# Weight fetches of the first stages issued behind progress of TensorE, in an eight-layer kernel on eight cores

## The chip, the cores and the metric

The kernel runs on the 8 NeuronCores of one Trainium2 chip, four on each of two dies. Each core has TensorE (PE), VectorE (DVE), ScalarE (ACT), GpSimd (POOL) and SyncE (SP); SP does no arithmetic here, it only issues DMAs. The cores exchange nothing: each runs one program of 10,783 instructions on its own data. The metric is the device time of the slowest core in microseconds. The kernel before takes 713.84 us, the median of two runs (710.88 and 716.80).

## The reference, cut to what matters

The input is four sequences of 512 tokens with 256 channels. Eight blocks follow one another, each of the form `x = x + block(layernorm(x))`:

```
ssm -> ffn -> local attention -> ffn -> latent attention -> modulated -> shared-key attention -> modulated
```

Three of them matter for the change. The state-space block projects x to 512 channels, takes a causal convolution of four taps, a SiLU, a softplus step size per head and a diagonal scan over the tokens, gates the result and projects it back. The feed-forward block (ffn) turns its input by a Walsh-Hadamard transform with signs, then

```
x_up   = x @ W_up.T   * scale ;  x_gate = x @ W_gate.T * scale
x      = fwht(silu(x_gate) * x_up * sign) @ W_down.T * scale
```

with 1024 inner channels. The local attention block needs query, key, value and memory projections. Everything is float32.

## The kernel before, in words

Two cores share one sequence. Each core carries all 512 tokens through the first seven blocks and only its own half through the last, so that every core loads all weights, some 14 MB, from HBM. A block's 512 tokens are treated as two halves of 256 (`s` = 0, 1), and channels lie on the 128 partitions.

The order of the work is a list, `PLAN`, written by `make_plan`. Its entries are stages such as `("nT", 1, 0)`, the transposed input of layer 1 for half 0, or `("hid", 1, 0, j)`, two of the eight 128-channel groups of layer 1's inner activations. Every engine walks the same list and runs its own part of each stage; semaphores tie them. `filled` of a PSUM bank is the semaphore that PE raises when the bank holds the result of a stage.

The beginning runs so. PE transposes both halves of the input (`nT` 0,0 and 0,1), and then the stage `ssm` follows (`ssm`, from about line 1120). In it PE computes the convolution input (`ssm_in`), the gates (`ssm_gate`) and the step sizes (`dt_w`), and between them it folds the Hadamard matrix into the up and gate weights of the ffn: eight calls of `fold_wide`, each two products of `had` with a 512-column piece of `stage_ug` (2 MB in all). The first of them, `fold_wide(0)`, comes after the fourth gate. ACT writes each result into `up_w[0]` or `gate_w[0]`. DVE does the taps, the four scans (L1568) and the two gating operations behind each scan (L1571, L1573), whose results `comb` the products `to_out` (L1181) need.

The down weights of the ffn take another way. POOL waits for `stage_down` (1 MB, semaphore `down_in`) and adds and subtracts in three passes of four operations each between two buffers (`prepare`, through the helper at L1829). POOL runs every operation alone and in order; behind `prepare` stand the power functions for the rstd of layer 1 (L1829, `rstd`), without which DVE cannot normalise (L1275), and PE cannot start `nT` 1,0. PE's `fold_down` (L1107) waits for the last of the three passes and stands just before `nT` 1,0.

After that PE runs `hid` 1,0,0 to 1,0,3, `hid` 1,1,0, `down` 1,0, `hid` 1,1,1, `hid` 1,1,2, then `nT` 2,0, `wo_a`, and the projections of the local attention. `wo_a` on PE needs `wo_in`, on DVE also `mod_in`. The projections need `first_in`. Their results are split into three bfloat16 parts and spread over partitions by DMAs `stacks<-part` (L767) on SP's queue and for a few on POOL's; the attention of layer 2 starts when these have landed. `resident` holds constants that are first used in layer 4 (by DVE and PE in the stage `c`) and later.

SP issues all weight fetches at the top of its program, before it walks the list. Each `dma_start` goes on one hardware queue in this order: x half 0, ident, x half 1, ssm_in, four small vectors, ssm_gate, down_in, had and signs, fold_in, late_in (spread, ssm_out), ff_scale, first_in, wo_in, mod_in, resident. None of them waits for a semaphore. `ff_scale` is written as 2048 elements of four bytes each, and DVE needs it at the end of the stage `ssm` (L1576).

Of the kernel before, what the change touches and what calls it, by code (L numbers as in the profile page):

```python
# [399 lines left out]
HIDS = {stage[1:]: n for n, stage in enumerate([x for x in PLAN if x[0] == "hid"])}  # L400
# [32 lines left out]
def build(nc, d, out, values):  # L433

    with ExitStack() as ctx:
        def sb(name, shape, dt=F32):
            return ctx.enter_context(nc.sbuf_tensor(name, shape, dt))

        def signal(name):
            return Signal(ctx.enter_context(nc.semaphore(name)), values.setdefault(name, {}))  # L440

        def bank(name, shape):
            t = ctx.enter_context(nc.psum_tensor(name, shape, F32))
            return Bank(t, signal(name + "_filled"), signal(name + "_act"), signal(name + "_dve"))

        def cut(region, at, shape):

            n = 1
            for k in shape[1:]:
                n *= k  # L450
            v = region[0:shape[0], at:at + n]
            if len(shape) == 3:
                v = v.rearrange("p (a b) -> p a b", a=shape[1])
            elif len(shape) == 4:
                v = v.rearrange("p (a b c) -> p a b c", a=shape[1], b=shape[2])
            return v, at + n
# [26 lines left out]
        mod_ln = sb("mod_ln", [P, 2, DK])  # L483
# [3 lines left out]
        up_w, gate_w, down_w = [], [], []  # L487
# [42 lines left out]
        nT = sb("nT", [P, DK, T])  # L530
# [51 lines left out]
        stage_down, at = cut(k_all, at, [P, FJ, D])  # L582
# [5 lines left out]
        score = [bank(f"score{i}", [P, 2, T]) for i in range(2)]  # L588
# [4 lines left out]
        def fold_bank(n):  # L593
            return (single[0], pv)[n % 2]
# [11 lines left out]
        down_in = signal("down_in")  # L606
        wo_in = signal("wo_in")
        mod_in = signal("mod_in")
# [50 lines left out]
        def ring(*key):  # L659
            return single[RING[key]]  # L660
# [119 lines left out]
        with nc.Block() as block:  # L780
# [1168 lines left out]
            def _(sp):  # L1949
                def fetch(sig, key, pairs):  # L1950
                    for dst, src in pairs:
                        sp.dma_start(dst, src).then_inc(*sig.next(key, 16))
# [9 lines left out]
                def whole(pairs):  # L1962
                    return [(dst[tuple(slice(None) for _ in dst.shape)], d[name]) for dst, name in pairs]
# [4 lines left out]
                fetch(ssm_w_in, "all", whole([(ssm_in, "ssm_in")]))  # L1968
                fetch(vec_in, "vec", whole([(ssm_vec, "ssm_vec"), (conv_w, "conv_w"), (dt_w, "dt_w"), (dt_b, "dt_b")]))
                fetch(ssm_gate_in, "all", whole([(ssm_gate, "ssm_gate")]))  # L1970
                fetch(down_in, "all", whole([(stage_down, "ff_down")]))
                fetch(sign_in, "all", whole([(had, "had"), (ff_sign, "ff_sign"), (mem_w, "mem_w")])
                      + [(ff_out[:, :], d["ff_out"][:, 0, :])])
                fetch(fold_in, "all", whole([(stage_ug, "ff_ug")]))
                fetch(late_in, "all", whole([(spread, "spread"), (ssm_out, "ssm_out")]))
                sp.dma_start(ff_scale[:, :, :], d["ff_scale"][0:1, :, :].rearrange("o w (j p) -> p (o w) j", p=P),
                             allow_slow_non_contiguous=True).then_inc(*scale_in.next("all", 16))
                fetch(first_in, "all", whole([(loc_q, "loc_q"), (loc_kv, "loc_kv"), (loc_mem, "loc_mem")]))
                fetch(wo_in, "all", whole([(stage_wo, "mod_o"), (mod_a, "mod_a")]))
                fetch(mod_in, "all", whole([(mod_ln, "mod_ln"), (gate_w[1], "mod_in"), (up_w[1], "mod_up"), (down_w[1], "mod_down")]))  # L1980
                fetch(resident, "all", whole([(ident_b, "ident_b"), (causal, "causal"), (own_mask, "own_mask"), (own_w, "own_w"),
                                              (lat_c, "lat_c"), (lat_cb, "lat_cb"), (lat_rot, "lat_rot"), (lat_d, "lat_d"),
                                              (lat_db, "lat_db"), (lat_o, "lat_o")]))
# [159 lines left out]
```

## Time and profile before

| | us |
|---|---|
| median of two runs | 713.84 |
| the profiled execution | 714.83 |
| its span, slowest core (core 5) | 713.0 |
| span of the other cores | 697.9 to 710.7 |
| PE busy | 632.7 (89%) |
| DVE busy | 412.5 (58%) |
| ACT busy | 283.2 (40%) |
| POOL busy | 151.5 (21%) |
| first slices of 17.8 us: GB/s moved | 253, 249, 113, 0, 1 |

The span runs from the first to the last instruction of the slowest core; the profiled execution took 1.8 us more than it. Busy times overlap, so they do not add up to the span. The granted clock of PE is a share of 2.4 GHz; its mean over core 5 is 0.893, over core 6, the fastest, 0.914. The DMA share of a stretch is the mean busy share of the core's 16 DMA engines.

### The profile page before, as it was taken

To read this page: it belongs to the slowest core of one execution; us is meant where nothing else is said; L and a number is where in the kernel's file an instruction comes from. 1 tells how busy PE (TensorE), PEld (TensorE's weight loads), DVE (VectorE), ACT (ScalarE), POOL (GpSimd) and SP (SyncE) were. 2 spreads that over 40 slices of the span, in tenths; PEclk is the share of its full clock that TensorE was granted. 3 is DMA by queue.
4 is the path that set the end of the run, shared out by engine and by line. 5 is a ranking of instruction groups with operands and counts; after the bars stand their busy time and mean duration, and the time that the engine had idled before them with its cause. 6 is when DMAs were issued, how large, how long until landed. Compare 5 with 4: busy or idle time off the path is not lost.

```text
span 713.0 us, 10783 instructions; the slowest of 8 cores (697.9 to 713.0 us)
## 1 busy us (share of the span) xinstructions
PE 632.7 (89%) x4003; PEld 374.5 (53%) x4003; DVE 412.5 (58%) x899; ACT 283.2 (40%) x462; POOL 151.5 (21%) x231
## 2 busy tenths in 40 slices
PE   8989997599999999958999689999996999876988
PEld 5346885034444468823445357834774344452566
DVE  2766547589888534547883443383533887564332
ACT  2742122055677731211756143127110176631630
POOL 4605013011754610021112021021001111321100
PEclk9899999579999999965999789889987599995998
DMA  8830005224100000474114304100301300074000
GB/s 253 249 113 0 1 12 66 24 38 83 32 3 2 2 1 1 55 80 74 32 33 51 39 4 62 27 2 3 67 1 31 37 2 2 1 98 37 3 1 15
DMA packets 28803, 29.16 MB, mean 41 GB/s; under 512 B 8456, under 2 KB 25352, under 8 KB 28112
## 3 DMA queue, kind: packets, MB, share of 16 engines
q1 hardware_dynamic: 27680, 25.98, 20.4%
q0 software_dynamic: 1072, 2.49, 2.4%
q8 instruction: 32, 0.52, 0.3%
q14 instruction: 19, 0.16, 0.1%
HBM read 13.97 MB, written 0.26 MB: 20 GB/s over the span
## 4 chain that ended last, share of the span: by engine, by line
PE 71%; DVE 14%; DMA 5%; ACT 4%; issue 3%; POOL 2%; SPq 2%; DVEq 0%; ACTq 0%; POOLq 0%
PE score L786 11%; PE pv L1005 10%; PE row L786 9%; PE score L981 9%; PE row L917 7%; PE score L1067 7%; PE row L1089 7%; DVE peaks L1403 6%; DMA stacks<-part 3%; PE row L1016 2%; DMA stacks<-peak_part 2%; PE row L795 1%; PE pv L786 1%; PE row L952 1%; DVE early_peaks L1416 1%
## 5 line engine op out<-in xcount | busy, mean ns | idle before, releaser
L1403 DVE TENSOR_REDUCE peaks<-row 128x1 f32<-128x512 f32 (+3 forms) x336 | 192.5, 620 | 58.1 <-PE row L917 34.1
L1664 ACT ACTIVATE probs<-score 128x1024 f32<-128x1024 f32 (+1 forms) x168 | 165.1, 984 | 76.0 <-PE score L981 54.2
L917 PE MATMUL row<-stacks 96*128 96x512 bf16 (+3 forms) x336 | 116.6, 412 | 25.2 <-DMA stacks<-part 15.2
L981 PE MATMUL score<-stacks 99*128 99x256 bf16 (+1 forms) x672 | 109.3, 277 | 4.6 <-DMA stacks<-peak_part 4.0
L1005 PE MATMUL pv<-probs,values 128*17 128x256 f32 (+1 forms) x1344 | 103.5, 380 | 6.3 <-ACT oT L1686 4.4
L981 PEld LDWEIGHTS score<-stacks 99*128 99x128 bf16 x672 | 60.7, 100 | 52.0 <-issue 38.2
L1829 POOL TENSOR_TENSOR peak_rest<-peak_rest,peak_part 8x128 f32<-8x128 f32 (+1 forms) x44 | 18.3, 417 | 237.1 <-ACT peak_rest L1678 236.4
L917 PEld LDWEIGHTS row<-stacks 96*128 96x128 bf16 x336 | 34.9, 104 | 61.3 <-DVE peaks L1403 33.8
L786 PE MATMUL score<-nT,wide 128*128 128x256 f32 x240 | 62.7, 410 | 4.2 <-DVE exact L1308 2.6
L1829 POOL TENSOR_TENSOR rstd<-veps,minus_half 128x1 f32<-128x1 f32 (+2 forms) x22 | 16.0, 729 | 224.0 <-DVE veps L1244 223.7
L786 PEld LDWEIGHTS score<-nT,wide 128*128 128x128 f32 x240 | 48.4, 206 | 13.6 <-issue 6.6
L1005 PEld LDWEIGHTS pv<-probs,values 128*17 128x17 f32 x1344 | 22.4, 95 | 62.1 <-issue 37.1
L1464 DVE SCALAR_TENSOR_TENSOR silu_g<-silu_g,score 128x512 f32<-128x512 f32 x28 | 19.2, 687 | 60.0 <-ACT silu_g L1698 30.2
L1089 PE MATMUL row<-wide,stacks 128*128 128x256 f32 x224 | 51.3, 388 | 0.8 <-issue 0.8
L1677 ACT ACTIVATE peak_part<-row 8x128 bf16<-8x128 f32 (+1 forms) x44 | 11.7, 266 | 92.6 <-PE row L952 92.3
L1067 PE MATMUL score<-nT,wide 128*128 128x256 f32 x192 | 47.6, 393 | 0.0
L1089 PEld LDWEIGHTS row<-wide,stacks 128*128 128x128 f32 x224 | 43.3, 195 | 7.2 <-issue 1.2
L1427 DVE RECIPROCAL recip<-row 128x8 f32<-128x8 f32 x44 | 8.8, 199 | 58.5 <-PE row L1016 58.5
L1067 PEld LDWEIGHTS score<-nT,wide 128*128 128x128 f32 x192 | 38.0, 198 | 5.7
L1698 ACT ACTIVATE silu_g<-score,ff_scale 128x256 f32<-128x256 f32 x32 | 13.4, 471 | 58.7 <-PE score L1067 58.7
L786 PE MATMUL row<-nT,small 128*128 128x256 f32 (+1 forms) x96 | 25.8, 418 | 0.9 <-ACT nT L1600 0.9
L1600 ACT ACTIVATE nT<-row 128x512 f32<-128x512 f32 x16 | 9.5, 596 | 40.7 <-PE row L795 40.7
(199 smaller groups left out, 793.1 us busy)
## 6 DMA issues: line engine op xcount, KB each, us to landing
stacks<-part SPq DMA_DIRECT2D x75, 128.0 KB
stacks<-in_ff_ug SPq DMA_DIRECT2D x1, 2048.0 KB, 13.5
stacks<-peak_part SPq DMA_DIRECT2D x120, 2.0 KB
stacks<-part POOLq DMA_DIRECT2D x15, 128.0 KB, 4.8
stacks<-part SPq DMA_DIRECT2D x19, 64.0 KB
stacks<-in_ff_down SPq DMA_DIRECT2D x1, 1024.0 KB, 9.1
wide<-in_mod_in SPq DMA_DIRECT2D x1, 1024.0 KB, 8.1
wide<-in_mod_up SPq DMA_DIRECT2D x1, 1024.0 KB, 10.8
```

What stands on the lines that cost most here:

```text
L786: last = nc.tensor.matmul(dst, w, v, start=i == 0, stop=i == len(pairs) - 1)
L917: last = nc.tensor.matmul(b.t[:, 0:keys - k0], query(m, STACK, t), keys_of(l)[0:STACK, head_of_keys(kind, h), k0:keys], start=True, stop=k ...
L981: last = nc.tensor.matmul(dst, keys_of(l)[0:STACK + 3, head_of_keys(kind, h), kt * P:kt * P + P], src, start=True, stop=not masked)
L1005: last = nc.tensor.matmul(b.t[32 * c:32 * c + VW, q0:H], values_at(l)[:, kt, hk, :], probs[:, n % 2, c, q0:], start=kt == 0, stop=kt == la ...
L1016: last = nc.tensor.transpose(b.t[:, t * P:t * P + P], oT[:, q % 2, t * P:t * P + P], ident[:, :])
L1067: last = nc.tensor.matmul(b.t[:, 0, ts], gate_w[i][:, k, o], src[:, k, cols], start=k == 0 and (kind != "modulated" or c == 0), stop=kind ...
L1089: last = nc.tensor.matmul(b.t[:, 0:D], hidden[s][:, j, t * P:t * P + P], down_w[i][:, j, :], start=j == 0, stop=j == FJ - 1)
L1403: ins = nc.vector.tensor_reduce(peak_of(m, t), b.t[:, 0:keys], AX.X, ALU.max, negate=True)
L1464: link(nc.vector.scalar_tensor_tensor(gate, gate, 1.0, b.t[:, 0, :], ALU.add, ALU.mult))
L1664: nc.scalar.activation(probs[:, n % 2, :, q0:], b.t[:, :, :].rearrange("p a (b t) -> p (a b) t", b=2)[:, :, q0:], ACT.Exp, scale=(8.0 if M ...
L1698: last = nc.scalar.activation(silu_g[:, n % 2, ts], b.t[:, 0, ts], ACT.Tanh, scale=ff_scale[:, 1, 2 * j + c:2 * j + c + 1])
L1829: op(*args, **more).then_inc(*sig.next(key))
```

## The change

SP issues the same transfers, of the same bytes into the same tiles, in another order and behind waits. `fold_in` (2 MB) and `late_in` wait for the second transpose of layer 0. `down_in` (1 MB) moves from before the signs to behind them all and waits, with `ff_scale` after it, for the first `fold_wide`. `first_in` and `wo_in` wait for `hid` 1,0,0. The three large parts of `mod_in` are issued one at a time behind `hid` 1,0,1 to 1,0,3, and `resident` behind `hid` 1,1,0. No other engine's program changes.

```diff
                 fetch(ssm_gate_in, "all", whole([(ssm_gate, "ssm_gate")]))
-                fetch(down_in, "all", whole([(stage_down, "ff_down")]))
                 fetch(sign_in, "all", whole([(had, "had"), (ff_sign, "ff_sign"), (mem_w, "mem_w")])
                       + [(ff_out[:, :], d["ff_out"][:, 0, :])])
+                sp.wait_ge(*ring("nT", 0, 1).filled.at(("nT", 0, 1)))
                 fetch(fold_in, "all", whole([(stage_ug, "ff_ug")]))
                 fetch(late_in, "all", whole([(spread, "spread"), (ssm_out, "ssm_out")]))
+                sp.wait_ge(*fold_bank(0).filled.at(("fold", 0)))
+                fetch(down_in, "all", whole([(stage_down, "ff_down")]))
                 sp.dma_start(ff_scale[:, :, :], d["ff_scale"][0:1, :, :].rearrange("o w (j p) -> p (o w) j", p=P),
                              allow_slow_non_contiguous=True).then_inc(*scale_in.next("all", 16))
+
+                def hidden_made(l, s, j):
+                    sp.wait_ge(*score[HIDS[l, s, j] % 2].filled.at(("hid", l, s, j)))
+
+                hidden_made(1, 0, 0)
                 fetch(first_in, "all", whole([(loc_q, "loc_q"), (loc_kv, "loc_kv"), (loc_mem, "loc_mem")]))
                 fetch(wo_in, "all", whole([(stage_wo, "mod_o"), (mod_a, "mod_a")]))
-                fetch(mod_in, "all", whole([(mod_ln, "mod_ln"), (gate_w[1], "mod_in"), (up_w[1], "mod_up"), (down_w[1], "mod_down")]))
+                for j, pairs in enumerate(([(mod_ln, "mod_ln"), (gate_w[1], "mod_in")], [(up_w[1], "mod_up")], [(down_w[1], "mod_down")])):
+                    hidden_made(1, 0, j + 1)
+                    fetch(mod_in, "all", whole(pairs))
+                hidden_made(1, 1, 0)
                 fetch(resident, "all", whole([(ident_b, "ident_b"), (causal, "causal"), (own_mask, "own_mask"), (own_w, "own_w"),
```

## Rows read from the trace of the kernel before

**Rows 1.** Page, part 4: engines on the chain that ended last, shares of the span.

```profile
PE 71%; DVE 14%; DMA 5%; ACT 4%; issue 3%; POOL 2%; SPq 2%; DVEq 0%; ACTq 0%; POOLq 0%
```

**Rows 2.** Stretches: us, busy of PE, PEld, DVE, ACT, POOL, clock, DMA share, GB/s.

```profile
20.00:30.00 10.00, 10.00 (x19) 2.27 (x18) 6.72 (x11) 7.88 (x12) 9.45 (x8) 0.81 0.80 200
60.00:100.00 40.00, 38.90 (x178) 31.78 (x178) 21.38 (x51) 8.82 (x19) 11.56 (x11) 1.00 0.00 1
440.00:460.00 20.00, 20.00 (x86) 16.74 (x85) 8.48 (x14) 4.02 (x7) 1.31 (x2) 0.86 0.40 53
690.00:710.00 20.00, 20.00 (x85) 16.76 (x83) 5.93 (x9) 2.13 (x4) 0.00 (x0) 0.86 0.02 7
```

**Rows 3.** Chain in order of time, 0 to 150 us: start, length, what.

```profile
9.53 0.79 PE row L795 x4
...
32.19 2.10 PE row L786 x4
...
54.83 3.45 PE score L1181 x16
...
61.72 1.72 PE row L1107 x4
...
66.75 1.73 PE score L1067 x8
...
82.72 1.73 PE score L1067 x8
...
122.39 10.64 DMA stacks<-part
```

**Rows 4.** SP's issues in order of time: start us, us to issue.

```profile
26.49 1.51 SPq L1952 DMA_DIRECT2D ident_b<-in_ident_b  x1
...
35.84 0.67 SPq L1952 DMA_DIRECT2D lat_o<-in_lat_o  x1
```

**Rows 5.** DMA issues: tile, queue, count, size, median us from issue to landing.

```profile
stacks<-in_ff_ug SPq DMA_DIRECT2D x1, 2048.0 KB, 13.5
...
stacks<-in_ff_down SPq DMA_DIRECT2D x1, 1024.0 KB, 9.1
...
small<-in_mod_qkv SPq DMA_DIRECT2D x1, 768.0 KB, 4.9
```

**Rows 6.** POOL's timeline, 0 to 60 us, with the idle time before and its releaser.

```profile
14.11 5.42 POOL L1829 TENSOR_TENSOR wide<-stacks 128x512 f32<-128x512 f32 x4 [5.08 <-DMA stacks<-in_ff_down]
...
59.57 0.71 POOL L1829 TENSOR_TENSOR rstd<-veps,minus_half 128x2 f32<-128x2 f32 x1 [29.16 <-DVE veps L1244]
```

**Rows 7.** DVE's groups by form, 34 to 58 us: count, busy us, mean ns.

```profile
L1568 DVE TENSOR_TENSOR_SCAN silu_g<-stacks 128x512 f32<-128x512 f32 x4 | 4.9, 1224 | 0.1
L1571 DVE SCALAR_TENSOR_TENSOR stacks<-silu_g,ssm_vec,stacks 128x512 f32<-128x512 f32 x4 | 3.0, 752 | 0.1
...
L1573 DVE SCALAR_TENSOR_TENSOR stacks<-stacks 128x512 f32<-128x512 f32 x4 | 2.8, 691 | 0.1
```

**Rows 8.** DVE's groups by form, 11 to 31 us.

```profile
L1537 DVE SCALAR_TENSOR_TENSOR exact<-row,conv_w,exact 128x511 f32<-128x511 f32 x3 | 2.2, 743 | 7.2 <-ACT exact L1725 7.2
```

**Rows 9.** POOL's and DVE's timelines near 180, 608 and 628 us.

```profile
178.23 2.85 POOL L1829 TENSOR_SCALAR wide<-wide,mod_ln 128x1024 f32<-128x1024 f32 x1 [0.19 <-POOL peak_part L1829]
...
180.16 0.48 DVE L1435 SCALAR_TENSOR_TENSOR x<-heads_out,mem_w,x 128x256 f32<-128x256 f32 x1
...
608.16 1.04 POOL L1829 TENSOR_TENSOR rstd<-veps,minus_half 128x4 f32<-128x4 f32 x1 [6.68 <-DVE veps L1244]
...
628.56 1.38 POOL L1829 TENSOR_TENSOR rstd<-veps,minus_half 128x4 f32<-128x4 f32 x1 [14.12 <-DVE veps L1244]
...
628.39 1.02 DVE L1343 TENSOR_TENSOR part<-rest,part 128x512 bf16<-128x512 f32 x2
```

**Rows 10.** Timeline, first use of the local weights, and DVE's last gating operation.

```profile
99.68 3.00 PE L786 MATMUL row<-nT,small 128*64 128x256 f32 x12 [0.18 <-ACT nT L1600]
...
54.86 0.69 DVE L1573 SCALAR_TENSOR_TENSOR stacks<-stacks 128x512 f32<-128x512 f32 x1
```

## Prediction, written before the changed kernel was run

> **What bounds the kernel now.** I read the shares of the chain of waits first, then the stretches with clock and DMA share, then the chain in order of time up to 150 us, and last the queues of SP, POOL and DVE in the stretch that the change touches. The reader should see in the shares that PE holds 71% of the chain and DMA only 5% [rows 1]. In the order of time, from the end of the second transpose (9.53 + 0.79 = 10.32 us) on, the chain is products of PE with a few operations of ACT and DVE between them, and no weight fetch. Its first DMA after that is the 10.64 us of `stacks<-part` at 122.39 [rows 3], which the change does not edit. So the early fetches are hidden today, and moving a hidden transfer later can gain only through what it disturbs: here the clock. The stretch from 20 to 30 us ran at a granted clock of 0.81 with the DMA engines 0.80 busy, that from 60 to 100 us at 1.00, the level of 2.4 GHz, with no DMA [rows 2].
>
> **The new times of the waits.** All are read on core 5, whose span is the slowest. The second transpose is filled at 10.32. `fold_wide(0)` is the four records at 32.19, filled at 32.19 + 2.10 = 34.29. `hid` 1,0,0 is filled at 66.75 + 1.73 = 68.48 and `hid` 1,1,0 at 84.45; the three between them follow about 4.0 us apart, a quarter of the difference [rows 3].
>
> **fold_in and late_in.** Their issue moves from about 8 to 10.4 us, but 1 MB less stands ahead of them. The 2 MB landed 13.5 us after issue with that ahead [rows 5]; taking this as the upper end they land at 10.4 + 13.5 = 23.9 us, and the first user starts at 32.19. Cover 8.3 us, cost 0. If the cover were gone, each us of lateness would cost PE one. `ssm_out` and `spread`, 0.5 MB behind it, have users at 36 us and later. Removing 1 MB from before the signs lets those land earlier, but the chain there does not wait for them: gain 0.
>
> **down_in.** This is the one step with a thin cover. Issue at 34.29 + 0.4 = 34.7. Landing: the lower end is the 4.9 us of `mod_qkv`, 768 KB, issued into a quiet queue in the middle of the kernel; the upper end is the 9.1 us of `down_in` itself, with other weights around it [rows 5]. The queue will be quiet at 34 us, so I take the near row scaled a little up for its third more bytes, 5.9 us, and get 34.3 + 5.9 = 40.2 us. In its old place POOL began `prepare` at 14.11 and was idle for 29.16 us ahead of the rstd at 59.57, so it ended at 30.41 and took 16.3 us [rows 6]. In its new place it ends at 40.2 + 16.3 = 56.5 us, and with 9.1 us for the landing at 59.7.
>
> When is it needed? The rstd of layer 1 started at 59.57 [rows 6], and PE's `fold_down` began at 61.72 and ran to 63.44, where `nT` 1,0 follows [rows 3]. Between rstd and transpose lie 0.71 us of POOL and 0.7 us of normalising, so the rstd could start at 62.0 without moving the transpose, and `fold_down` could take `prepare` as late as 61.7. Behind POOL's wait are queued just these rstds and the clearing of the stacks. The cover is therefore 61.7 - 56.5 = 5.2 us at my value and 2.0 us at the upper end. Cost 0 at both ends, as long as `prepare` itself stays at 16.3 us.
>
> **Does `prepare` stay at 16.3 us in its new place?** In the old place DVE ran the taps (L1537), each with one input from PSUM, at 743 ns [rows 8]. In the new place it runs the scans (1224 ns) and L1571 and L1573 (752 and 691 ns), whose two tensor inputs both lie in SBUF [rows 7]. From 40.2 us on, one L1573 and three full sets remain: 0.69 + 3 x 2.67 = 8.7 us. No row shows this pair of kinds. The nearest rows disagree mildly. L1435, also with two SBUF inputs, ran inside a 2.85 us POOL operation in 0.48 us, and neither shows a delay. But the rstd of four columns, 1.04 us at 608, took 1.38 us at 628, where two DVE subtractions with two SBUF inputs covered 0.85 us of it [rows 9]. Lower end 0. By the rstd pair POOL loses 0.34 us per 0.85 us of overlap, so 0.40 x 8.7 = 3.5 us, which puts the end at 60.0: still inside 61.7. The upper end is full exclusion: POOL ends at 56.5 + 8.7 = 65.2, and DVE's ten operations each wait for half a POOL add of 5.42 / 4 = 1.36 us [rows 6] on average, 6.8 us, or for a whole one at worst, 13.6 us, so that its last gating ends that much later than 54.86 + 0.69 = 55.55 [rows 10]. I take the value between the two mild rows, 0 to 3.5 us, and so a cost of 0.
>
> The Trainium skill, in "SBUF — State Buffer", section "Who interferes with whom", says that a VectorE instruction with two SBUF inputs contends with a GpSimd instruction that reads SBUF, and that the second of the two to issue is blocked until the first has finished. By this rule the sum would carry the upper end. The trace agrees in part: the rstd of 1.38 us against 1.04 us shows a delay, the L1435 row shows none.
>
> **ff_scale.** Issued behind `down_in`, near 35 us; even with the 13.5 us of the longest row here [rows 5] it lands before DVE's use after 55.55 [rows 10]. Cost 0.
>
> **first_in, wo_in, mod_in.** Issued at 68.5, then at about 72.5, 76.5 and 80.5. Each of the last three is 1 MB; with 5.9 to 9.1 us as above the last lands at 86 to 90. First use is at 99.68 on PE [rows 10], and `mod_in` on DVE about 1.5 us later. Cover 9 us or more, cost 0. Without it, PE would stand at the projections.
>
> **resident.** Ten fetches; SP took 26.49 to 36.51, so 10.0 us, to issue them [rows 4]. From 84.45 they are out by 94.5 us. What is queued behind them on SP are the `stacks<-part` DMAs, which cannot start before the projections of 99.68 have been split. Lower end 4.9 us, upper 9.1 us to land: 99.4 to 103.6. At the upper end their tail shares the DMA engines with the first stacks, up to 2 us, far from the last stacks that start at about 122.4 [rows 3]. Cost 0; bound above 2 us.
>
> **The clock.** The same bytes move, 3 MB of them now during the dense products of 66 to 95 us. The trace has dense stretches of this kind at 0.86 with DMA share 0.40 and with 0.02, and one at 1.00 with none [rows 2], so it does not tie the clock to the transfers. The 20 us at 0.86 cost PE 20 x 0.14 = 2.8 us against the full level, and the 10 us at 0.81 another 1.9. Bounds: one more stretch of 2.8 us or two, +2.8 to +5.6; the one around 20 to 30 us gone, with its edges, -2.8. I take 0, because the transfers up to 20 us, ahead of that stretch, stay nearly the same.
>
> **Sum.** 714.83 us for the profiled execution, plus 0 for each step, is 714.8. The median of the two runs is 1.0 us lower, 713.84. I forecast 714 us.
>
> **Rivals.**
> A: **POOL and DVE hold each other up between 40 and 56 us**, or `down_in` lands late. It ends slower. Place: the rstd and `fold_down` ahead of `nT` 1,0. It decides once `prepare` ends after 61.7 us, that is once landing and collisions together add more than 5.2 us. For it: the two-input operations of DVE in the new place, and the 1.38 us rstd. Against it: L1435, and 16.3 us of `prepare` beside the taps. Price at full exclusion: for POOL 65.2 - 61.7 = 3.5 us; for DVE 6.8 us less the 1.0 us between 55.55 and the last products of `to_out`, at 54.83 + 3.45 / 2 = 56.55 [rows 3], so 5.8 us. Both delays run side by side. Time 717 to 720, most likely 719; with a whole add each, 13.6 - 1.0 = 12.6 us, 727.
> B: **one or two more throttled stretches**, now that transfers run beside the dense products. For it: 0.86 at 440 to 460 with DMA. Against it: 0.86 at 690 to 710 without. Time 717 to 720.
> C: **the early throttled stretch shrinks or goes**, since between 24 and 34 us nothing is fetched any more. For it: 0.81 with DMA 0.80 against 1.00 with none. Against it: up to 20 us nearly the same transfers run. Time 714 less 2.8, so 711, with two such stretches gone 708.
> That the change moves no transfer can be excluded: SP had issued everything by 36.51 us [rows 4], and the new waits end at 34 to 84 us.
>
> **How the numbers follow.** Chances: forecast 0.53, own range 711 to 718, which is what two runs of one kernel differ by, with the small costs; A 0.20; B 0.12; C 0.12; other 0.03. The range 708 to 722 takes in B and C whole and A without its worst end, and leaves out about 0.15. A measurement of this kernel tells from no change about 2%, or 14 us: faster means below 699.6, slower above 728.1. No case above reaches either; only the unnamed ones and the worst of A do. Faster 0.02, same 0.94, slower 0.04.
>
> **What would show it.** In the changed kernel's trace: `ff_down` landing near 40 us and POOL's first add just after; `prepare` ending at 56.5 to 60; the means of L1568, L1571, L1573 still 1224, 752 and 691 ns; `nT` 1,0 near 63.4 on a core with the same clock, and PE with no idle before it; no DMA in the chain before the stacks; DMA share above zero in 68 to 97 us with a clock of 1.00. The forecast is wrong if PE stands idle before `fold_down` or `nT` 1,0, if the projections near 100 us wait for a DMA, or if the clock of 60 to 110 us falls below 0.95.

## The result, and the profile after

The changed kernel takes 717.58 us, the median of 43 runs (lowest 712.92); the kernel before, run beside it, takes 710.88 us, the median of 42. The ratio is 1.0087, with a 95% interval from 1.0069 to 1.0104. So the change costs about 0.87% of 710.88, or 6.2 us: within 2%, but clearly a loss. When the cores of one die get a lower clock than those of the other, a run takes up to tens of us longer, so the ratios, and the times and spans of the experiments, leave such runs and such dies out.

The forecast was 714 us with a cost of 0 at every step. The number is inside the range of 708 to 722, but 717.58 lies at the upper edge of the forecast's own 711 to 718 and in the 717 to 720 that rivals A and B named. The forecast stood on 713.84 us for the kernel before, which takes 710.88 here: the measured loss is 6.2 us, where 714 against 713.84 meant none.

The page of the kernel after, its span, busy times and shares of the chain of waits:

```profile
span 710.4 us, 10783 instructions; the slowest of 8 cores (705.0 to 710.4 us)
...
PE 628.6 (88%) x4003; PEld 372.4 (52%) x4003; DVE 419.7 (59%) x899; ACT 282.8 (40%) x462; POOL 155.9 (22%) x231
...
PE 69%; DVE 15%; DMA 5%; ACT 4%; issue 3%; SPq 2%; POOL 1%; DVEq 0%; ACTq 0%
```

The chain is PE's as before, DMA holds the same 5%, and DVE has 15% where it had 14% [rows 1]. The profiled execution took 712.17 us and its slowest core 710.4, less than the 714.83 and 713.0 of the profiled execution before. Which core is slowest depends on the low clock late in the kernel (core 5 before had stretches of 15.2 us at 0.81 from 441, 512 and 695 us), so I compared instants, each taken on all eight cores, with the median of the eight:

| instant (us) | before | after | shift |
|---|---|---|---|
| `fold_wide(0)` starts | 30.83 | 30.12 | -0.7 |
| DVE ends its last gating operation | 53.54 | 57.63 | +4.1 |
| the transpose `nT` 1,0 starts | 61.26 | 65.07 | +3.8 |
| from `nT` 1,0 to `wo_a` | 35.24 | 37.79 | +2.6 |
| the attention of layer 2 starts | 131.99 | 138.11 | +6.1 |
| span | 704.4 | 707.2 | +2.9 |

The loss arises in two places, one before `nT` 1,0 and one behind it. By the start of the attention it has reached 6.1 us, but in this pair of executions 3.2 us of it come back before the end. The late stretches of low clock fell differently: cores 4 and 5 had three of 15.2 us at 0.81 behind 430 us before and one after, cores 6 and 7 one before and two after. So that 6.1 lies near the 6.2 of the comparison proves nothing about the rest of the kernel.

**Where the first 3.8 us arose.** POOL's timeline after, core 0, around `prepare` and the first rstd:

```profile
39.86 6.87 POOL L1829 TENSOR_TENSOR wide<-stacks 128x512 f32<-128x512 f32 x4 [30.66 <-DMA stacks<-in_ff_down]
...
53.65 6.90 POOL L1829 TENSOR_TENSOR wide<-stacks 128x512 f32<-128x512 f32 x4
61.45 0.71 POOL L1829 TENSOR_TENSOR rstd<-veps,minus_half 128x2 f32<-128x2 f32 x1 [0.91 <-DVE veps L1244]
```

A pass of four adds takes 6.8 to 6.9 us where it took 5.42 [rows 6], so `prepare` takes 20.7 us and ends at 60.55 (21.4 us in the median of the cores, 16.3 before). The rstd did not wait for POOL even so: POOL stood idle for 0.91 us ahead of it, waiting for DVE. On six of the eight cores it stood idle there for 0.9 to 3.2 us. On cores 5 and 6 the rstd followed `prepare` within 0.15 us, on core 5 at 62.13, but the transpose came no later behind DVE's last gating operation than elsewhere, 7.03 us.

DVE's groups by form after, core 0, 34 to 60 us, answering to rows 7:

```profile
L1568 DVE TENSOR_TENSOR_SCAN silu_g<-stacks 128x512 f32<-128x512 f32 x4 | 5.8, 1462 | 0.1
L1573 DVE SCALAR_TENSOR_TENSOR stacks<-stacks 128x512 f32<-128x512 f32 x4 | 5.7, 1416 | 0.1
L1571 DVE SCALAR_TENSOR_TENSOR stacks<-silu_g,ssm_vec,stacks 128x512 f32<-128x512 f32 x4 | 5.5, 1385 | 0.1
...
L1566 DVE SCALAR_TENSOR_TENSOR stacks<-row,ssm_vec,stacks 128x512 f32<-128x512 f32 x4 | 3.0, 751 | 3.3 <-ACT stacks L1748 3.2
```

The three lines whose tensor inputs both lie in SBUF are slower: the scan by 0.24 us each, L1571 by 0.63, L1573 by 0.73 [rows 7]. Four of each make 6.4 us; the first set ran ahead of the adds, so nine operations share this. L1566, which has one input from PSUM, runs at 751 ns beside the same adds, near the 743 ns of the taps, which have one too [rows 8].

DVE's timeline after on the same core shows the slowing set in with POOL's first add at 39.86 us:

```profile
38.48 0.75 DVE L1571 SCALAR_TENSOR_TENSOR stacks<-silu_g,ssm_vec,stacks 128x512 f32<-128x512 f32 x1
39.27 0.69 DVE L1573 SCALAR_TENSOR_TENSOR stacks<-stacks 128x512 f32<-128x512 f32 x1
...
42.27 1.61 DVE L1571 SCALAR_TENSOR_TENSOR stacks<-silu_g,ssm_vec,stacks 128x512 f32<-128x512 f32 x1
43.91 1.67 DVE L1573 SCALAR_TENSOR_TENSOR stacks<-stacks 128x512 f32<-128x512 f32 x1
```

The set before it runs as in rows 7; in the next one both operations take more than twice as long.

Not all of the 6.4 us reached the end of the stage. Before the change DVE waited for ACT ahead of its third and its fourth set; core 0 before:

```profile
44.60 0.75 DVE L1566 SCALAR_TENSOR_TENSOR stacks<-row,ssm_vec,stacks 128x512 f32<-128x512 f32 x1 [2.17 <-ACT stacks L1748]
...
49.30 0.75 DVE L1566 SCALAR_TENSOR_TENSOR stacks<-row,ssm_vec,stacks 128x512 f32<-128x512 f32 x1 [1.18 <-ACT stacks L1748]
```

Of these 3.35 us of waiting 1.02 are left after, so 2.3 us of the slowing were taken up there, and 6.4 - 2.3 = 4.1 us remain. Core 0's last gating operation ended at 58.00 instead of 52.82 us, 5.2 later, and by 1.1 of them the core had been late already at `fold_wide(0)`.

The chain in order of time after, core 0:

```profile
47.38 1.79 DVE silu_g L1568
...
49.20 1.58 DVE stacks L1571
...
50.81 1.65 DVE stacks L1573
...
56.34 1.67 DVE stacks L1573
...
58.05 1.99 PE score L1181 x8
...
63.48 1.72 PE row L1107 x4
...
127.05 10.90 DMA stacks<-part
```

From 46.6 to 58.0 us the chain now lies on DVE. PE's last product group waits for the last L1573, and `fold_down` comes at 63.36 us in the median of the cores, where it came at 59.54.

From the last gating operation to the transpose lie 7.72 us on every core before, and 7.03 to 7.05 on five cores after: 0.7 us of the delay is taken up on PE. On the other three, cores 2, 4 and 7, it is 8.7 to 9.8 us. There PE had stood idle for 3.5 to 3.6 us ahead of the last products (on cores 0, 3, 5 and 6 for 1.7 to 2.2, on core 1 for 3.53), and the granted clock then fell to its level of 1.2 GHz, 0.50, for 3.4 to 6.8 us. Core 2, PE's last product group and the stretch behind it:

```profile
57.13 3.78 PE L1181 MATMUL score<-small,stacks 128*128 128x256 f32 x8 [3.57 <-DVE stacks L1573]
```

```profile
58.00:62.00 4.00, 4.00 (x9) 2.75 (x9) 2.96 (x10) 0.00 (x0) 0.86 (x2) 0.50 0.00 0
```

That costs these three cores another 1.7 to 2.7 us. It goes with the long wait of PE that the slowing of DVE made, though core 1 waited as long and kept its clock. A stretch at 0.50 that begins between 54 and 61 us stands on one to three cores of each of the four profiles in which `down_in` is late, and in none of the other ten. So the 3.8 us are about 4.1 - 0.7 = 3.4 us on a core at full clock, and more where the clock fell. The first long DMA on the chain is again the one of the stacks, and no weight fetch stands on it.

**Where the other 2.6 us arose.** Two stretches of core 0 and one of core 7 after (us, busy of PE, PEld, DVE, ACT, POOL, granted clock, DMA share, GB/s):

```profile
60.00:100.00 40.00, 39.12 (x159) 30.89 (x158) 21.23 (x53) 7.48 (x16) 12.53 (x12) 0.94 0.45 135
79.00:91.00 12.00, 12.00 (x50) 10.29 (x49) 5.00 (x11) 2.51 (x6) 0.00 (x0) 0.86 0.80 260
```

```profile
79.00:100.00 21.00, 21.00 (x87) 17.98 (x86) 9.73 (x25) 2.52 (x6) 1.15 (x2) 0.86 0.64 207
```

The same 40 us had a clock of 1.00 before [rows 2]. Every core of this profile has stretches at 0.81 that begin near 79 to 82 us: 8.9 us of it on cores 0 to 3, with 4.7 more on cores 0 and 1, and 15.2 us on cores 4 to 7. At 0.19 below the full level that is 2.6 us on cores 0 and 1, 1.7 on cores 2 and 3 and 2.9 on cores 4 to 7; from `nT` 1,0 to `wo_a` these took 2.4, 1.6 and 2.7 us longer than before. So the low clock accounts for this part, core for core. What brought it is the open question.

**The transfers.** DMA issues after (tile, queue, count, size, median us from issue to landing):

```profile
stacks<-in_ff_ug SPq DMA_DIRECT2D x1, 2048.0 KB, 10.1
...
stacks<-in_ff_down SPq DMA_DIRECT2D x1, 1024.0 KB, 6.9
...
wide<-in_mod_down SPq DMA_DIRECT2D x1, 1024.0 KB, 6.0
```

All of them landed before their users; the point-by-point section below goes through them.

### The profile page after: what moved, and what is told of

Its sections match the earlier page's. It is cut to its first block, busy times and chain, and to the rows that moved or that the text cites. A ratio compares the mean times of both kernels' runs of the same rounds, so it can differ in the third digit from the quotient of the medians.

```text
span 710.4 us, 10783 instructions; the slowest of 8 cores (705.0 to 710.4 us)
## 1 busy us (share of the span) xinstructions
PE 628.6 (88%) x4003; PEld 372.4 (52%) x4003; DVE 419.7 (59%) x899; ACT 282.8 (40%) x462; POOL 155.9 (22%) x231
## 4 chain that ended last, share of the span: by engine, by line
PE 69%; DVE 15%; DMA 5%; ACT 4%; issue 3%; SPq 2%; POOL 1%; DVEq 0%; ACTq 0%
PE score L786 11%; PE pv L1005 10%; PE score L981 9%; PE row L786 9%; PE row L917 8%; PE score L1067 7%; PE row L1089 7%; DVE peaks L1403 6%; DMA stacks<-part 3%; PE row L1016 2%; DMA stacks<-peak_part 1%; PE row L795 1%; ACT probs L1664 1%; PE row L952 1%; DVE early_peaks L1416 1%
## 5 line engine op out<-in xcount | busy, mean ns | idle before, releaser
L786 PE MATMUL score<-nT,wide 128*128 128x256 f32 x240 | 60.1, 398 | 4.2 <-DVE exact L1308 2.6
L786 PEld LDWEIGHTS score<-nT,wide 128*128 128x128 f32 x240 | 46.6, 198 | 12.8 <-issue 6.4
L1089 PE MATMUL row<-wide,stacks 128*128 128x256 f32 x224 | 49.8, 381 | 0.8 <-issue 0.8
L1067 PE MATMUL score<-nT,wide 128*128 128x256 f32 x192 | 47.4, 392 | 0.0
L1067 PEld LDWEIGHTS score<-nT,wide 128*128 128x128 f32 x192 | 37.9, 197 | 5.4
## 6 DMA issues: line engine op xcount, KB each, us to landing
stacks<-in_ff_ug SPq DMA_DIRECT2D x1, 2048.0 KB, 10.1
```

Of the source, the lines that this page charges most:

```text
L786: last = nc.tensor.matmul(dst, w, v, start=i == 0, stop=i == len(pairs) - 1)
L1067: last = nc.tensor.matmul(b.t[:, 0, ts], gate_w[i][:, k, o], src[:, k, cols], start=k == 0 and (kind != "modulated" or c == 0), stop=kind ...
L1089: last = nc.tensor.matmul(b.t[:, 0:D], hidden[s][:, j, t * P:t * P + P], down_w[i][:, j, :], start=j == 0, stop=j == FJ - 1)
```

## The experiments

Four theories were on the table. **K**: the moved `prepare` and DVE's two-input operations slow each other (rival A). **T**: transfers beside the dense products lower the clock (rival B). **W**: SP's waits or the order of its queue cost time by themselves. **N**: neither is a real loss, the executions only differ. The instants below are again medians over the eight cores of each profile; the spans are medians over cores of all runs, beside the same for the kernel before on the same chip. The expectations call K "theory C" and T "theory F"; their rival L is that only lateness counts, without any slowing. Of the kernel before there is a profile on the first chip alone. The kernels that leave the first 60 us as they were start `nT` 1,0 at 61.54 us on the second chip, which the next part is about, and at 62.65, 61.63 and 61.63 on a third, a fourth and a fifth, against 61.26 on the first.

### Undoing the parts, on one chip

The changed kernel with `down_in` back in its old place:

```diff
+                fetch(down_in, "all", whole([(stage_down, "ff_down")]))
                 fetch(sign_in, "all", ...)
...
-                sp.wait_ge(*fold_bank(0).filled.at(("fold", 0)))
-                fetch(down_in, "all", whole([(stage_down, "ff_down")]))
```

> The changed kernel with one part undone: down_in is issued ahead of the signs and without a wait, as before the change. All other fetches keep their new waits. Theory C (collision): the changed kernel starts layer 1's first transpose 3.8 us later (median of the cores 65.1 against 61.3 us) since POOL's adds now run beside DVE operations with two SBUF inputs; with down_in early the means of L1568, L1571, L1573 go back to 1.22, 0.75, 0.69 us, a POOL add to 1.29 us, and the transpose back to 61.3. The 0.81 stretch near 80 us stays (theory F), so the ratio to before is 1.0036 (about 2.6 us). Rival L (the lateness is that of the fetches, fold_in too, not of the collision): the transpose stays later than 61.3 by some us although POOL is early, and the ratio stays near 1.0087.

Its means are 1.22, 0.75 and 0.69 us for L1568, L1571 and L1573 and 1.29 us for a POOL add, as before the change, and `nT` 1,0 starts at 62.23, later than the 61.3 expected. One of its eight times counts, 708.52 us, against 707.84 for the kernel before, the median of 16; a single time gives no ratio. The span is 701.5 us, that of the kernel before 701.9. The stretch from `nT` 1,0 to `wo_a` takes 35.24, with all the later waits in place. The stretch at 0.81 near 80 us that was expected to stay is absent.

The changed kernel without the five waits on `hid`:

```diff
-                hidden_made(1, 0, 0)
...
-                    hidden_made(1, 0, j + 1)
...
-                hidden_made(1, 1, 0)
```

> The changed kernel with the other part undone: first_in, wo_in, mod_in and resident are issued straight behind down_in and ff_scale, near 35 us, and wait for no hid stage. Theory F (fetches beside the dense products bring the throttled stretch): no stretch at 0.81 near 80 us on any core, from the first transpose of layer 1 to wo_a 35.2 us instead of 37.8, the collision of 3.8 us stays; ratio to before 1.0053. Rival (the stretch near 80 us comes of itself, from the later phase of the cores, whatever is fetched): it is there still, ratio 1.0087.

Ratio 1.0025 [0.9994, 1.0057]. The slow operations are still there (1.36, 1.59, 1.64 and 1.72 us), and `nT` 1,0 starts at 64.58; the cores' span is 703.6 against 701.9. The waits on `hid` are not what costs that. The interval of the ratio takes in 1, so the loss is seen in the instants and the spans, not in the time. That `wo_a` comes 35.24 us behind `nT` 1,0 was expected by T, but it says nothing for T: no profile of this chip has a short stretch at 0.81, with these waits or without.

Both edits in one kernel:

> down_in early and no hid waits; what is left of the change is the wait of fold_in and late_in for the second transpose and of ff_scale, first_in, wo_in, mod_in and resident for fold_wide(0). Theories C and F together: nothing is left of the loss, ratio 1.000 within 0.002; local attention starts at 132.0 us as before. If the fetches between 10 and 34 us had anything to do with the throttled stretch at 18 us, the pause in them would shorten it: then 0.997. If fold_in's wait costs something, above 1.002.

Ratio 0.9983 [0.9951, 1.0015]. `nT` 1,0 starts at 62.03 and the attention at 132.73, against 64.58 and 134.94 in the kernel with the late `down_in`. Nothing is left of the loss, as expected, and the wait of `fold_in` shows no cost. So the place of `down_in` alone is worth 2.6 us at `nT` 1,0, 2.2 us at the attention and 2.8 us in the cores' span (700.8 against 703.6).

### Transfers beside the dense products, without the rest

In the kernel before, 3 MB of weights fetched a second time where the change fetches them; the values are the same, and POOL waits for them only where it waits for the first copy of `mod_in`, near 170 us (that line is left out below):

```diff
+                for j, (tile, name) in enumerate(((gate_w[1], "mod_in"), (up_w[1], "mod_up"), (down_w[1], "mod_down"))):
+                    sp.wait_ge(*score[HIDS[1, 0, j + 1] % 2].filled.at(("hid", 1, 0, j + 1)))
+                    sp.wait_ge(*mod_in.at("all"))
+                    fetch(again_in, "all", whole([(tile, name)]))
```

> The kernel before with nothing moved, but the three 1 MB weights of mod_in are fetched a second time, into the same tiles with the same bytes, behind hid 1,0,1 to 1,0,3. Nothing waits for them before 170 us. Theory F: the DMA traffic alone brings the stretch at 0.81 near 80 us on all cores, ratio 1.0036, transposes at 61.3 us as before. Rival: no stretch there, ratio 1.000; then the stretch of the changed kernel has another cause.

Ratio 0.9987 [0.9955, 1.0019], and 35.24 us from `nT` 1,0 to `wo_a`. There was no 0.81 stretch near 80 us, but neither was there one near 18 us, where the profile of the kernel before had one on every core. This run showed no short 0.81 stretches at all, so the run does not decide about T. The same kernel was run on the third, the fourth and the fifth chip.

> The kernel before with the three 1 MB weights fetched a second time behind hid 1,0,1 to 1,0,3, once more, on a chip that may show the stretches. Theory F: where the changed kernel shows the stretch at 0.81 near 80 us, this one does too, ratio 1.0036. Rival: this one does not, ratio 1.000. On a chip without such stretches both theories say 1.000.

> The kernel before with the three 1 MB weights fetched a second time, a third time on whatever chip this set gets. Only where the chip shows a short stretch at 0.81 near 18 us does it tell: theory F expects one near 80 us as well, and 37.8 us instead of 35.2 from layer 1's first transpose to wo_a. The rival expects 35.2 us.

> The kernel before with the three 1 MB weights fetched a second time behind hid 1,0,1 to 1,0,3, on one more chip. The three chips so far showed no short stretch at 0.81 near 18 us in undisturbed dies, with or without the second fetch. If this one does: theory F expects a stretch near 80 us as well, and 37.8 us from layer 1's first transpose to wo_a; the rival 35.2 us. If it shows none near 18 us, the question stays open.

The third chip gave one time, 705.35 us against 705.34 for the kernel before; the fourth a ratio of 1.0008 [0.9925, 1.0092]; the fifth one time again, 705.20 us against 710.92 and 711.56. The stretch to `wo_a` took 35.2, 35.2 and 35.24 us. Core 0 on the third chip, 60 to 100 us:

```profile
60.00:100.00 40.00, 38.93 (x184) 32.75 (x183) 21.52 (x55) 7.90 (x19) 10.09 (x9) 1.00 0.23 80
```

Transfers at a share of 0.23, half of the 0.45 in the profile after, beside full PE load left the clock at 1.00. Yet these chips had no short 0.81 stretch near 18 us either, so they may not do at 80 us what the profile after shows.

### The changed kernel on other chips

> The changed kernel once more, beside the others of this set on one chip, since chips seem to differ in the short stretches at 0.81: the set before this one showed none near 18, 80, 440, 510 or 690 us in its fast runs, for any of its kernels. The collision does not depend on that: layer 1's first transpose at 64.5 to 65.1 us (median of the cores). If the chip has stretches at 0.81 near 18 us, theory F expects one near 80 us too and a ratio of 1.0087; if it has none, 1.0035 to 1.0055, the collision alone.

On the third chip: two times, 708.07 and 711.35 us, against one of the kernel before, 705.34. The slow operations are there (1.36, 1.48, 1.53 and 1.70 us), `nT` 1,0 starts at 64.34, just under the 64.5 expected, and the span is 703.8 against 699.8. Core 1, 60 to 100 us:

```profile
60.00:100.00 40.00, 39.11 (x174) 31.45 (x174) 21.92 (x54) 7.98 (x18) 12.03 (x12) 1.00 0.45 135
```

This is the same program, the same DMA share of 0.45 and the same 135 GB/s as in the profile after, at 1.00 instead of 0.94.

> The changed kernel on the same chip as the two others. Theory F: where it shows a stretch near 18 us it shows one near 80 us; where not, neither. The collision is there on every chip: L1571 above 1.3 us, layer 1's first transpose near 64.5 to 65.1 us.

On the fourth chip: two runs, 715.56 and 763.35 us, no ratio; in the first the clock of cores 0 and 1 fell to 0.81 behind 620 us. Means 1.36, 1.48, 1.64 and 1.70 us, `nT` 1,0 at 63.72, earlier than the 64.5 to 65.1 expected, and again 35.2 us from there to `wo_a`.

> The changed kernel with down_in early, once more, as all eight executions of the first try were disturbed. Theory C: transposes of layer 1 at 61.3 to 62.3, DVE's three means at 1.22, 0.75, 0.69 us. With a chip that has stretches at 0.81 near 18 us: one near 80 us and a ratio of 1.0036 (theory F); on one that has none: 1.000. Rival L: above 1.005 in both.

On the third chip. All six times, 719.39 to 723.27 us, are of the kind left out (of the first try, one of eight was not). The means are again 1.22, 0.75, 0.69 and 1.29. `nT` 1,0 starts at 62.63 in the median, and the span is 701.1. POOL on core 3, whose clock was not lowered:

```profile
14.13 5.40 POOL L1829 TENSOR_TENSOR wide<-stacks 128x512 f32<-128x512 f32 x4 [4.70 <-DMA stacks<-in_ff_down]
...
57.87 0.71 POOL L1829 TENSOR_TENSOR rstd<-veps,minus_half 128x2 f32<-128x2 f32 x1 [27.45 <-DVE veps L1244]
```

With the adds at 14 us a pass takes 5.40 us, and the rstd comes 3.6 us earlier than the 61.45 of core 0 above.

### POOL's adds alone, and a control

The kernel before with 12 more adds on POOL behind `fold_wide(0)`. No transfer is moved and no other engine waits for them; they write a buffer that is not read again.

```diff
+                        pool.wait_ge(*fold_bank(0).filled.at(("fold", 0)))
+                        for n in range(12):
+                            alone(pool_link, "more", nc.gpsimd.tensor_tensor, stage_down[:, 0:2, :],
+                                  down_w[0][:, 0:2, :], down_w[0][:, 2:4, :], ALU.add)
```

> The kernel before with nothing moved, but POOL does twelve more adds of 128x512 from down_w into the used staging buffer behind the first fold_wide. No engine waits for them but POOL itself, so nothing is late: only the collision with DVE is there. They start 5.5 us earlier than prepare does in the changed kernel, near 33 us, ahead of the first scan, and end near 54 us. Theory C (collision): the means over the sets they cover rise as in the changed kernel (L1568 to 1.3 to 1.5, L1571 1.4 to 1.6, L1573 1.4 to 1.65 us), an add takes 1.6 to 1.75 us, DVE's last gating ends 2 to 4 us later, and so does layer 1's first transpose; ratio 1.003 to 1.005. Rival L (only the late landing of down_in makes POOL's rstd late, DVE is not slowed): means as before, transpose at 61.3, ratio 1.000.

On the third chip: two times, 708.86 and 709.17 us, against 705.34: 3.5 to 3.8 us more. `nT` 1,0 starts at 64.98, and the span is 704.3 against 699.8. Core 5, DVE's groups by form from 31 to 60 us, and POOL's timeline:

```profile
L1568 DVE TENSOR_TENSOR_SCAN silu_g<-stacks 128x512 f32<-128x512 f32 x4 | 6.1, 1520 | 0.1
L1571 DVE SCALAR_TENSOR_TENSOR stacks<-silu_g,ssm_vec,stacks 128x512 f32<-128x512 f32 x4 | 5.5, 1368 | 0.1
L1573 DVE SCALAR_TENSOR_TENSOR stacks<-stacks 128x512 f32<-128x512 f32 x4 | 4.7, 1166 | 0.1
```

```profile
33.02 20.41 POOL L1829 TENSOR_TENSOR stacks<-wide 128x512 f32<-128x512 f32 x12 [0.98 <-PE row L786]
...
61.60 0.71 POOL L1829 TENSOR_TENSOR rstd<-veps,minus_half 128x2 f32<-128x2 f32 x1 [8.17 <-DVE veps L1244]
```

The adds end at 53.4, so the last operation of each line ran beside none at its old speed, and of L1573 the last two (0.69 us each; 1.64 and 1.65 beside adds). POOL then stands idle for 8.17 us until DVE delivers. Nothing can have waited for POOL here, and still the rstd is as late as in the changed kernel. So DVE's own slowing is enough to cost the time, and it comes from adds alone, with no fetch moved.

The control, on the fourth chip, puts another occupation of POOL in the same place, 16.7 us instead of 20.4, with operations that read nothing:

```diff
+                        for n in range(9):
+                            alone(pool_link, "more", nc.gpsimd.memset, stage_down[:, 0:8, :], 0.0)
```

> A control for the run with twelve more adds: the same place on POOL, behind the first fold_wide, but nine memsets of 128x2048 into the used staging buffer, which read nothing from SBUF. They end near 50 us at 1.8 us each, or later if they take longer. If what holds DVE is that both engines read SBUF, the means of L1568, L1571 and L1573 stay at 1.22, 0.75 and 0.69 us and layer 1's first transpose at 61.3 to 62.5. If any POOL work beside DVE holds it, they rise as with the adds, to 1.3 to 1.6 us.

Core 3, POOL's timeline, and DVE's groups by form:

```profile
32.18 16.70 POOL L1829 MEMSET stacks<- 128x2048 f32 x9 [0.96 <-PE row L786]
```

```profile
L1568 DVE TENSOR_TENSOR_SCAN silu_g<-stacks 128x512 f32<-128x512 f32 x4 | 4.9, 1224 | 0.1
...
L1573 DVE SCALAR_TENSOR_TENSOR stacks<-stacks 128x512 f32<-128x512 f32 x4 | 2.8, 692 | 0.1
```

The clears end at 48.88 us, so they cover three of the four scans and two of the four L1573, and the scans stay at 1224 ns and L1573 at 692, as in rows 7. `nT` 1,0 starts at 62.32, among the values of the kernels with an early `down_in`. Its one time is 707.86 us, inside the 703.99 to 710.91 of the five times of the kernel before.

**What follows.** K is shown: present whenever POOL's adds run beside the scans (the changed kernel in three profiles, the one without `hid` waits, the added adds), absent whenever they do not, and absent for clears. It costs 3.8 us at `nT` 1,0 in the first pair, 2.6 on the second chip, 1.7 and 2.3 on the third (64.34 against 62.63, the added adds' 64.98 against 62.65) and 1.4 on the fourth (63.72 against 62.32), and 1.7 to 4.5 us in the cores' spans. That both engines read SBUF is what the clears leave as the cause; other kinds of POOL work were not tried. W adds nothing that these runs can tell: with `down_in` early and every `hid` wait in place the cores' span is 701.5 against 701.9. N falls for the first term. T is neither shown nor excluded: its 2.6 us stand in the first comparison's profile alone. The later profiles show nothing of it, on three chips with the change's fetches and on four with the 3 MB fetched again. K and the stretch make 3.8 + 2.6 = 6.4 us, beside 6.2 measured on the chip where both were seen. The sum fits, but it rests on one pair of profiles whose spans differ by 2.9 us only, and the cause of the second term stays open. N is not excluded for that term.

## Why the prediction was right, and where it was not

- **What bounds the kernel**: held. DMA's share of the chain is 5% before and after; the loss is not a late transfer.
- **fold_in and late_in**: held. `ff_ug`, issued at 10.85 us, landed 10.1 us later, at 20.95, where 23.9 was the upper end, and `fold_wide(0)` started at 30.12, not later than before.
- **down_in**: landing took 6.9 us, between the bounds of 4.9 and 9.1 but 1.0 above the 5.9 taken. "The queue will be quiet" was the reason for the near row; the size was off, the cover was not. On core 0 POOL began at 39.86, since `fold_wide(0)` was itself earlier; 40.2 had been forecast. The forecast's sum used 34.3 where its own text puts the issue at 34.7; SP in fact issued 0.02 us behind the fill.
- **"Does `prepare` stay at 16.3 us in its new place?"**: **this is the step that failed.** I took a cost of 0. `prepare` took 20.7 us. Two things went wrong. The first is the rows chosen [rows 9]: L1435 ran beside an operation of POOL that reads one tensor, and the adds here read two. The rstd pair was nearer; its 3.5 us for POOL is not far from the 4.4 measured on core 0 (5.0 in the median). But DVE's subtraction of that pair never took over 692 ns (686 in the mean of 14), so it said nothing of DVE's side. Second, the deadline was set on POOL alone (61.7), where `prepare` ended at 60.55 on core 0 and just kept it; on core 5 it ended at 61.98, past it, and moved nothing. What came late was DVE: its last gating operation ended 4.1 us later. By the mild rows its own slowing had been taken as nothing. "No row shows this pair of kinds" was true, but the trace before did have an operation of DVE slowed beside the adds: L1556, with one tensor input, took 1.26 us on core 0, where `prepare` was still running, and 0.41 on core 5, where it had ended. Core 0 before:

```profile
25.41 5.41 POOL L1829 TENSOR_TENSOR wide<-stacks 128x512 f32<-128x512 f32 x4
...
29.84 1.26 DVE L1556 TENSOR_SCALAR heads_out<-heads_out 8x512 f32<-8x512 f32 x1 [0.16 <-ACT heads_out L1767]
```

The upper end had the right engine and nearly the right size for it: ten operations of DVE at half an add each were to cost 6.8 us; the nine that met the adds on core 0 cost 6.4. That the two meet so is partly luck, as POOL lost only about half of what full exclusion says. The way from there was missed: only the 1.0 us of slack on PE was taken off, which makes 5.8 and measured 0.7, and not the 2.3 us that DVE's own waits for ACT took up. 3.8 showed at `nT` 1,0.
- **The page's rule.** The Trainium skill, "SBUF — State Buffer", section "Who interferes with whom", had spoken against the change: two SBUF inputs on VectorE contend with a GpSimd instruction that reads SBUF, and one that only writes does not. The runs agree on the kinds (1385 and 1416 ns beside adds, 692 beside clears, 751 with a PSUM input). On the size they agree in part: both engines slowed, the scan only from 1224 to 1462 ns in the mean of core 0, and POOL lost 20.7 - 16.3 = 4.4 us there, not the 8.7 of full exclusion.
- **ff_scale, first_in, wo_in, mod_in**: held. The last of `mod_in` was issued at 83.40 and landed 6.0 us later, at 89.4, in the 86 to 90 forecast; nothing waited for them.
- **resident**: the cost of 0 held. SP issued it from 87.60 to 92.20. The issuing took 4.6 us, not 10.0, which made up for the later start, and no wait ahead of the stacks names it.
- **The clock**: cost 0 taken, with bounds of +2.8 to +5.6 for one or two stretches. In the profile after the clock of 60 to 110 us fell to 0.95 on core 0 and to 0.91 to 0.94 on cores 4 to 7; below 0.95 I had named as a sign against the forecast. It cost 2.6 us in the median. In the later profiles, on three chips, the same fetches left it at 1.00. So whether the transfers brought it is not shown.
- **Rival C** hardly came: the cores of the second die (4 to 7) have the same 15.2 us at 0.81 near 18 us before and after, those of the first 5.1 us instead of 7.1 to 7.5, which is 0.4 us. Core 7 after, with no transfer running, had the clock that core 5 before had at a DMA share of 0.80 [rows 2]:

```profile
20.00:30.00 10.00, 10.00 (x19) 2.84 (x18) 5.77 (x12) 6.66 (x10) 0.00 (x0) 0.81 0.00 0
```

So the number is inside the range because the range took in A and B. That it also lies inside the forecast's own 711 to 718 is luck: the kernel before came out 3 us faster than the base of the forecast, and on that base the measured loss gives 713.84 + 6.2 = 720.0 us. The likeliest case was not what happened: A happened, by DVE rather than by POOL, and in the profile after a low stretch as B described it as well.

## What to carry to other kernels

A fetch that is moved later takes the engine work that waits for it along; ask beside what that work now runs, not only whether it still ends in time. Where one engine's elementwise operations with two SBUF inputs meet adds on POOL, cost both engines, and look first at the one that lies on the chain: here POOL had time to spare and DVE had less. Then take off the waits that the slowed engine had anyway, and read every core of the trace for a case of the pair: engines that just miss each other on one core may meet on another. When transfers are hidden already, moving them has little to win, and small prices such as these decide the sign.

## What the runs showed of the hardware that was not expected

- The slowing reaches small operations. Beside the added adds, DVE's 8x512 operation L1561 took 1.63 us on five cores and 1.26 on three, where beside none it takes 0.68 (core 0 after: it ran before the adds began). So eight partitions can wait as long as 128 do.
- It reaches operations with one tensor input too. L1576 on 128x8 took 1.12 to 1.14 us in the changed kernel and 0.17 before; L1556 on 8x512 took 1.01 to 1.50 us before on the four cores where `prepare` was still running, and 0.41 to 0.42 on the others. L1577, two inputs of 128x8 right behind L1576, stayed at 0.17 us even where an add still ran.
- Two-input operations about double (0.75 and 0.69 us to 1.4 to 1.7), while the scan, longer by itself, grows less (a core's mean goes from 1.22 to 1.36 in the median over the cores; single scans took up to 1.79 in the chain above and 2.08 beside the added adds), and a POOL add by a third (1.29 to 1.7). Neither engine is simply stopped until the other has finished.
- Short stretches at 0.81 are not always there: the first comparison's profiles have them near 18 us on every core, and near 80 us with the changed kernel; on the four chips of the later runs none stands there under the same dense products, but for two cores of a die whose clock was low through most of the first 130 us. So a clock effect of a few us wants a second chip before it is put down to the kernel.
